# Turning scaled values in fp32 before they are rounded to bf16, and four fillers in place of ten around a turn

## Chip, cores and metric
One Trainium2 chip, eight cores. Each core computes one of eight sequences on its own; nothing is exchanged. The metric is the device time in microseconds of the slowest core, median of the runs shown. A core has TensorE (matmuls, written to eight PSUM banks of 128x512 fp32), VectorE, ScalarE, GpSimd and SyncE, which run their own instruction lists and meet by semaphores.

## What is computed
Four layers, each a cross attention and a feed-forward part, on x of 128 tokens by 128 features per sequence. The change touches two parts:

```python
# layer 2, feed-forward: weights and activations are quantised
def _act_quant(x):
    scale = 127.0 / jnp.clip(jnp.max(jnp.abs(x), axis=-1, keepdims=True), 1e-05)
    xq = jnp.clip(jnp.round(x * scale), -128.0, 127.0) / scale
    return x + jax.lax.stop_gradient(xq - x)
...
gate = jax.nn.silu(_bitlinear(x, w_gate))      # 128 -> 512
up = _bitlinear(x, w_up)                       # 128 -> 512
return _bitlinear(gate * up, w_down)           # 512 -> 128

# layer 3, attention: linear, 8 heads of 64
q = layer_norm(q, ln_q_g, ln_q_b)
q = jax.nn.softmax(q, axis=-1) * SCALE
k = jax.nn.softmax(k, axis=2)
ctx = jnp.einsum('bhnd,bhne->bhde', k, v)
out = jnp.einsum('bhnd,bhde->bhne', q, ctx)
out = layer_norm(out, ln_out_g, ln_out_b)
return out @ Wout
```

## The kernel before
All activations stay in SBUF. Each engine has one hand-written list of instructions in one order for the whole program: attention(0), experts(0), attention(1), experts(1), attention(2), bit_ffn(), linear_attention(), experts(2). A `wait_ge` in a list holds all that stands behind it on that engine. The loads are all issued at the start by SyncE; the last ones land by about 54 us.

Rounding is done with a magic number: adding MAGIC in fp32 rounds the sum to a whole number, and subtracting it again leaves the rounded value. On VectorE, `bit_ffn` finds the largest absolute value of the normed input (L1155), makes the scale (L1142, L1143), and writes xr = xn * scale + MAGIC in fp32 (L1157). A second instruction (L1158) subtracts MAGIC, clips at 127 and writes xq in bf16. TensorE turns xq (a transpose against the identity, L1622) into bank 4 as bf16, and VectorE copies it into xqT, clipping at -128 (L1166). Between the two, VectorE makes the two scales asc for the gate and up products (L1163, twice). Gate and up are L1626 and L1627; ScalarE applies Silu (L703), VectorE multiplies (L1172).

The product of 128x512, hh, is quantised in the same way in two halves of 256 columns: VectorE makes the first half of hr (L1176), ScalarE the second (L706); VectorE makes both halves of hq (L1180); TensorE turns four blocks of 128 (L1636) into banks 2 and 5; VectorE copies them to hqT (L1183, two halves); TensorE multiplies by the down weights (L1643).

In `linear_attention`, ScalarE makes qe, the exponential of q, in two halves (L717); TensorE turns it in four blocks (L1669); ScalarE copies the two halves of the turned qe out of the banks (L514, the helper that copies); TensorE multiplies by Bd, the context (L1676); VectorE divides by the softmax sums (L1215), whose reciprocal is L1212. The result is turned (L1683) and copied to o3T by ScalarE (L514, tile Km, whose memory it uses).

`keep_clock(n)` (L1462) issues n matmuls of ones by ones into bank 7, whose result nobody reads. There is a call of nine ahead of the turns of qe and one behind them, and others at the places where TensorE would have nothing else. An fp32 matmul is two records in the trace, a turn is one.

The trace names tiles by their memory: hr, qe, o3 and the scaled halves are all `early`.

Of the kernel before, what the change touches and what calls it, by code (L numbers as in the profile page):

```python
# [6 lines left out]
T, D = 128, 128  # L7
# [8 lines left out]
MAGIC = 1.5 * 2.0 ** 23  # L16
# [46 lines left out]
def build(nc, x_in, ctx_in, gens_in, consts_in, params_in, rows_in, moe0_in, moe1_in, moe2_in, out):  # L63
    fp32, bf16, f32r, u32 = mybir.dt.float32, mybir.dt.bfloat16, mybir.dt.float32r, mybir.dt.uint32
    ALU, ACT, AX = mybir.AluOpType, mybir.ActivationFunctionType, mybir.AxisListType
# [4 lines left out]
    with ctx:  # L70
        def sb(name, shape, dt=fp32):
            return ctx.enter_context(nc.sbuf_tensor(name, shape, dt))

        def sem(name):
            return ctx.enter_context(nc.semaphore(name))
# [36 lines left out]
        def row(name, lo=0, n=None):  # L112
# [3 lines left out]
        ident = sb("ident", [128, 128])[:]  # L116
        mask4 = sb("mask4", [128, HG])
        identb = sb("identb", [128, 128], bf16)
# [13 lines left out]
        xn = sb("xn", [T, 8, D])  # L132
# [76 lines left out]
        asc = sb("asc", [T, 6])  # L209
        hsc = sb("hsc", [T, 6])  # L210
        xr = sb("xr", [T, D])
        xq = sb("xq", [T, D], bf16)
        xqT = sb("xqT", [D, T], bf16)
        hgate, hh, hr = [late[:, INNER * k:INNER * (k + 1)] for k in range(3)]
        hq = sb("hq", [T, 512], bf16)
        hqT = sb("hqT", [128, 512], bf16)


# [24 lines left out]
        bank = [ctx.enter_context(nc.psum_tensor(f"bank{i}", [128, 512], fp32)) for i in range(8)]  # L243
# [39 lines left out]
            "tanh_ready")]  # L283
        wabs_ready, wtot_ps, wsc_ready, wscaled, wq_ready = [sem(n) for n in (
            "wabs_ready", "wtot_ps", "wsc_ready", "wscaled", "wq_ready")]
        xq_ready, xqT_ps, xqT_ready, asc_ready, gu_ps, gate_ready, scale_ready, hr_ready, hr_other, hq_ready, hqT_ps, hqT_ready, dn_ps = [sem(n) for n in (
            "xq_ready", "xqT_ps", "xqT_ready", "asc_ready", "gu_ps", "gate_ready", "scale_ready", "hr_ready", "hr_other", "hq_ready", "hqT_ps", "hqT_ready", "dn_ps")]
        linear_ps, kmax_ready, ekT_ready, ek_ready, v3_ready, ctx_copied, bd_ready, null_ready = [
            sem(n) for n in ("linear_ps", "kmax_ready", "ekT_ready", "ek_ready", "v3_ready", "ctx_copied",
                             "bd_ready", "null_ready")]  # L290
# [8 lines left out]
        HALVES = [slice(0, INNER // 2), slice(INNER // 2, INNER)]  # L299
        HEAD_HALVES = [slice(0, LH // 2), slice(LH // 2, LH)]  # L300
        HQT_BANKS = [2, 5]
# [441 lines left out]
        def _(dve):  # L743
            steps = [0]

            def link(ins):

                steps[0] += 1
                ins.then_inc(dchain, 1)
                dve.wait_ge(dchain, steps[0])  # L750
# [389 lines left out]
            def quant_scales(sc, guard, ready=None):  # L1140

                link(nc.vector.tensor_scalar(sc[:, 1:2], sc[:, 0:1], guard, 1.0 / 127.0, ALU.max, ALU.mult))  # L1142
                inverse = nc.vector.reciprocal(sc[:, 2:3], sc[:, 1:2])  # L1143
                if ready is None:
                    link(inverse)
                else:
                    inverse.then_inc(ready, 1)
                    dve.wait_ge(ready, 1)

            def bit_ffn():  # L1150


                layer_norm(5)
                dve.wait_ge(xn_ready, 6)
                link(nc.vector.tensor_reduce(asc[:, 0:1], xn[:, 5], AX.X, ALU.max, apply_absolute_value=True))  # L1155
                quant_scales(asc[:], 1e-5 * EPS ** 0.5)
                link(nc.vector.tensor_scalar(xr[:], xn[:, 5], asc[:, 2:3], MAGIC, ALU.mult, ALU.add))  # L1157
                nc.vector.tensor_scalar(xq[:], xr[:], MAGIC, 127.0, ALU.subtract, ALU.min).then_inc(xq_ready, 1)  # L1158

                dve.wait_ge(rstd_ready, 6)  # L1160
                dve.wait_ge(wsc_ready, 1)
                for k in range(2):
                    nc.vector.tensor_scalar(asc[:, 4 + k:5 + k], asc[:, 1:2], rstd[:, 5:6], wsc[:, 0, k:k + 1], ALU.mult,  # L1163
                                            ALU.mult).then_inc(asc_ready, 1)
                dve.wait_ge(xqT_ps, 1)
                nc.vector.tensor_scalar(xqT[:], bank[4][:].bitcast(bf16)[:, 0:T], -128.0, None, ALU.max).then_inc(xqT_ready, 1)  # L1166
                residual(2)
                dve.wait_ge(asc_ready, 2)
                dve.wait_ge(gu_ps, 2)
                for i, c in enumerate(HALVES):  # L1170
                    dve.wait_ge(gate_ready, i + 1)
                    last = nc.vector.scalar_tensor_tensor(hh[:, c], bank[1][:, c], asc[:, 5:6], hgate[:, c], ALU.mult, ALU.mult)  # L1172
                link(last)
                link(nc.vector.tensor_reduce(hsc[:, 0:1], hh, AX.X, ALU.max, apply_absolute_value=True))
                quant_scales(hsc[:], 1e-5, scale_ready)
                nc.vector.tensor_scalar(hr[:, HALVES[0]], hh[:, HALVES[0]], hsc[:, 2:3], MAGIC, ALU.mult, ALU.add).then_inc(hr_ready, 1)  # L1176
                nc.vector.tensor_scalar(hsc[:, 4:5], hsc[:, 1:2], wsc[:, 0, 2:3], None, ALU.mult)
                for i, c in enumerate(HALVES):
                    dve.wait_ge(hr_ready, 1) if i == 0 else dve.wait_ge(hr_other, 1)
                    nc.vector.tensor_scalar(hq[:, c], hr[:, c], MAGIC, 127.0, ALU.subtract, ALU.min).then_inc(hq_ready, 1)  # L1180
                for i, c in enumerate(HALVES):
                    dve.wait_ge(hqT_ps, i + 1)
                    nc.vector.tensor_scalar(hqT[:, c], bank[HQT_BANKS[i]][:].bitcast(bf16)[:, 0:256], -128.0, None,  # L1183
                                            ALU.max).then_inc(hqT_ready, 1)
                dve.wait_ge(dn_ps, 1)
                dve.wait_ge(x_ready, sums[0])
                link_x(nc.vector.scalar_tensor_tensor(x[:], bank[3][:, 0:128], hsc[:, 4:5], x[:], ALU.mult, ALU.add))
# [58 lines left out]
        def _(pe):  # L1246
# [211 lines left out]
            def keep_clock(n, ps=7):  # L1458


                for _ in range(n):
                    mm(bank[ps][:, 0:128], ones[:], ones[:], start=True, stop=True)  # L1462
# [156 lines left out]

            def bit_ffn():  # L1620
                pe.wait_ge(xq_ready, 1)
                nc.tensor.transpose(bank[4][:].bitcast(bf16)[:, 0:T], xq[:], identb[:]).then_inc(xqT_ps, 1)  # L1622
                keep_clock(1)
                pe.wait_ge(wq_ready, 2)
                pe.wait_ge(xqT_ready, 1)
                mm(bank[0][:], xqT[:], wq[:, 0, :], start=True, stop=True).then_inc(gu_ps, 1)  # L1626
                mm(bank[1][:], xqT[:], wq[:, 1, :], start=True, stop=True).then_inc(gu_ps, 1)  # L1627
                pe.wait_ge(turned_weights, 2)
                for j in range(BLOCKS):
                    block = wq_turned[:, 128 * j:128 * (j + 1)]  # L1630
                    last = mm(bank[6][:, 0:128], block, block, start=j == 0, stop=j == BLOCKS - 1)
                last.then_inc(gram_ps, 1)
                keep_clock(7)
                for j in range(4):
                    pe.wait_ge(hq_ready, j // 2 + 1)
                    last = nc.tensor.transpose(bank[HQT_BANKS[j // 2]][:].bitcast(bf16)[:, 128 * (j % 2):128 * (j % 2) + 128],  # L1636
                                               hq[:, 128 * j:128 * j + 128], identb[:])
                    if j % 2:
                        last.then_inc(hqT_ps, 1)
                pe.wait_ge(wq_ready, 3)  # L1640
                for j in range(4):
                    pe.wait_ge(hqT_ready, j // 2 + 1)
                    last = mm(bank[3][:, 0:128], hqT[:, 128 * j:128 * j + 128], wq[:, 2, 128 * j:128 * j + 128], start=j == 0,  # L1643
                              stop=j == 3)
                last.then_inc(dn_ps, 1)

            def linear_attention():
# [14 lines left out]
                for j in range(BLOCKS):  # L1662
                    last = mm(bank[6][:, 128:256], ones[:], gwo[:, j], start=j == 0, stop=j == BLOCKS - 1, skip_group_check=True)
                last.then_inc(lno_ps, 1)
                keep_clock(9)
                for j in range(BLOCKS):
                    cols = slice(128 * j, 128 * (j + 1))
                    pe.wait_ge(qe_ready, j // 2 + 1)
                    turned = nc.tensor.transpose(bank[QET_BANKS[j // 2]][:, cols], qe[:, cols], ident)  # L1669
                    if j % 2:  # L1670
                        turned.then_inc(qeT_ps, 1)
                keep_clock(1)
                pe.wait_ge(bd_ready, 2)
                for j in range(BLOCKS):
                    pe.wait_ge(qeT_ready, j // 2 + 1)
                    last = mm(bank[O3_BANKS[j // 2]][:, 128 * j:128 * (j + 1)], qeT[:, j], Bd[:, j], start=True, stop=True)  # L1676
# [10 lines left out]
                for j in range(BLOCKS):  # L1687
                    pe.wait_ge(o3T_ready, j // 2 + 1)
                    last = mm(bank[5][:, 0:128], o3T[:, j], gwo[:, j], start=j == 0, stop=j == BLOCKS - 1)
# [28 lines left out]
            for j in range(BLOCKS):  # L1718
                last = nc.tensor.transpose(bank[6][:, 128 * j:128 * (j + 1)], wq_centred[:, 128 * j:128 * (j + 1)], ident)  # L1719
# [100 lines left out]
```

## Time and profile before

| | us |
|---|---|
| median of 3 runs | 122.42 (122.26 to 122.43) |
| profiled execution | 122.73 |
| its span, slowest core (core 0) | 121.0 |
| spans of the eight cores | 119.7 to 121.0 |
| granted TensorE clock, all cores | 1.000 |

Busy on core 0: TensorE 111.0 us (92%), of which fillers 22.1; VectorE 71.1; ScalarE 63.1; GpSimd 27.2. TensorE's busy time includes fillers, so it doesn't tell what the end waits for. The chain of waits does: it goes back from the last instruction, at each step to what released it. A line of it is start, duration, what; "issue" is time in which an engine waited for nothing that the profile shows. In a timeline a line is start, duration, engine, line, operation, written tile, read tile, shapes, count, and in brackets the idle time ahead and what ended it. PE is TensorE's matmul, PEld its weight load, DVE VectorE, ACT ScalarE, POOL GpSimd.

### The profile page before, as it was taken

The numbers are of one execution on the slowest core, as the hardware profiler recorded it, in microseconds if no ns is written. First come the engines' busy times: TensorE is split into PE (matmuls) and PEld (weight loads), VectorE is DVE, ScalarE is ACT, GpSimd is POOL, SyncE is SP. The second block draws the span as 40 slices with busy tenths as digits, with TensorE's granted clock in tenths as the row PEclk, the third lists the DMA queues.
The fourth block names the chain that finished last, engine by engine and source line by source line (L and its number), as shares of the span: only waits on it lengthen the run. The fifth ranks groups of instructions, "written<-read, shape, count | busy, mean of one in ns | idle before, by whom it ended". The sixth has DMA issues, their size and how long they took to land.

```text
span 121.0 us, 2821 instructions; the slowest of 8 cores (119.7 to 121.0 us)
## 1 busy us (share of the span) xinstructions
PE 111.0 (92%) x1061; PEld 98.2 (81%) x1061; DVE 71.1 (59%) x256; ACT 63.1 (52%) x184; POOL 27.2 (22%) x54
## 2 busy tenths in 40 slices
PE   6989997999999999996999989978799998999992
PEld 6968985999987799784799956666679987999991
DVE  1348377534658688565389975976955665432141
ACT  4023823575428899892176276842700543585650
POOL 5129926284003000200960016101001003000000
DMA  2689999999999999710000000000000000000000
GB/s 43 117 234 203 253 235 322 319 325 321 298 356 328 323 315 324 285 76 0 0 0 5 3 0 3 5 0 0 0 0 5 0 0 0 0 5 3 0 0 24
DMA packets 4048, 14.31 MB, mean 118 GB/s; under 512 B 577, under 2 KB 1730, under 8 KB 3394
## 3 DMA queue, kind: packets, MB, share of 16 engines
q1 hardware_dynamic: 4034, 14.13, 38.1%
q8 instruction: 8, 0.13, 0.4%
q14 instruction: 6, 0.05, 0.1%
HBM read 14.06 MB, written 0.07 MB: 117 GB/s over the span
## 4 chain that ended last, share of the span: by engine, by line
PE 66%; DVE 16%; ACT 6%; DMA 4%; issue 4%; SPq 1%; POOLq 0%; POOL 0%; DVEq 0%
PE bank L1550 16%; PE bank L1569 12%; PE bank L1462 5%; PE bank L1338 5%; ACT hs L562 5%; DMA params<-params_in 4%; PE bank L1476 4%; PE bank L1292 2%; PE bank L1301 2%; DVE rinv L878 2%; DVE negmb L869 2%; PE bank L1325 1%; PE bank L1444 1%; PE bank L1256 1%; DVE bn L763 1%
## 5 line engine op out<-in xcount | busy, mean ns | idle before, releaser
L1462 PE MATMUL bank<-ones 128*128 128x128 f32 x144 | 22.1, 301 | 1.1 <-POOL ones L405 1.1
L1550 PE MATMUL bank<-xnT,moe 128*128 128x128 f32 x160 | 21.8, 278 | 0.3 <-DVE xnT L790 0.3
L1462 PEld LDWEIGHTS bank<-ones 128*128 128x128 f32 x144 | 20.4, 217 | 1.1 <-POOL ones L405 1.1
L1550 PEld LDWEIGHTS bank<-xnT,moe 128*128 128x128 f32 x160 | 19.5, 192 | 0.7 <-DVE xnT L790 0.7
L663 ACT ACTIVATE hs<-bank,moe 128x128 f32<-128x128 f32 x48 | 14.0, 369 | 8.2 <-PE bank L1550 8.2
L1569 PE MATMUL bank<-moe,hs 128*128 128x128 f32 x120 | 16.6, 278 | 0.0
L1569 PEld LDWEIGHTS bank<-moe,hs 128*128 128x128 f32 x120 | 14.8, 192 | 0.4
L399 POOL TENSOR_TENSOR rstd<-veps,neghalf 128x1 f32<-128x1 f32 x7 | 3.9, 558 | 38.5 <-DVE veps L776 32.8
L1021 DVE SCALAR_TENSOR_TENSOR acc<-bank,wgt,acc 128x128 f32<-128x128 f32 x16 | 5.6, 349 | 10.2 <-PE bank L1569 10.1
L514 ACT ACTIVATE early<-bank 128x384 f32<-128x384 f32 (+2 forms) x10 | 4.7, 480 | 5.9 <-PE bank L1719 1.7
L1476 PE MATMUL bank<-early 128*128 128x128 f32 x48 | 6.6, 281 | 0.0
L1476 PEld LDWEIGHTS bank<-early 128*128 128x128 f32 x48 | 5.8, 191 | 0.5 <-issue 0.4
L562 ACT ACTIVATE hs<-bank,negF 128x128 f32<-128x128 f32 x16 | 5.6, 402 | 0.4 <-DVE negF L921 0.4
L1301 PEld LDWEIGHTS bank<-qT,Km 32*128 32x128 f32 x96 | 5.0, 186 | 0.8 <-issue 0.5
L1301 PE MATMUL bank<-qT,Km 32*128 32x128 f32 x96 | 5.6, 275 | 0.0
L659 ACT ACTIVATE hg<-bank 128x256 f32<-128x256 f32 x8 | 3.1, 386 | 4.8 <-PE bank L1550 4.8
L606 ACT ACTIVATE Ex<-bank 128x512 f32<-128x512 f32 x8 | 4.5, 599 | 1.6 <-PE bank L1325 1.6
L1338 PE MATMUL bank<-Ex,Oz 128*32 128x128 f32 x96 | 5.3, 280 | 0.0
L869 DVE TENSOR_REDUCE negmb<-bank 128x4 bf16<-128x512 f32 x8 | 5.0, 684 | 0.4 <-PE bank L1292 0.4
L1338 PE MATMUL bank<-Ex,Vz 128*32 128x128 f32 x96 | 5.0, 273 | 0.0
L878 DVE RECIPROCAL rinv<-bank 128x128 f32<-128x128 f32 x3 | 2.9, 958 | 3.5 <-PE bank L1338 3.5
L403 POOL TENSOR_TENSOR rs<-ve,neghalf 128x1 f32<-128x1 f32 x2 | 1.1, 568 | 16.5 <-DVE ve L1196 9.6
(329 smaller groups left out, 217.8 us busy)
## 6 DMA issues: line engine op xcount, KB each, us to landing
moe<-moe_in SPq DMA_DIRECT2D x4, 1028.0 KB, 16.9
moe<-moe_in SPq DMA_DIRECT2D x4, 768.0 KB, 19.9
moe<-moe_in SPq DMA_DIRECT2D x4, 514.0 KB, 12.5
params<-params_in SPq DMA_DIRECT2D x1, 1100.0 KB, 11.6
params<-params_in SPq DMA_DIRECT2D x1, 802.0 KB, 8.1
params<-params_in SPq DMA_DIRECT2D x1, 768.0 KB, 10.0
params<-params_in SPq DMA_DIRECT2D x1, 455.0 KB, 5.6
early<-gens_in SPq DMA_DIRECT2D x1, 384.0 KB, 5.4
```

The lines of the kernel that those rows point to most:

```text
L514: copy = lambda dst, src: nc.scalar.activation(dst, src, ACT.Copy)
L562: last = nc.scalar.activation(Ein[:, T * h:T * (h + 1)], bank[S_BANKS[1][r]][:, T * (h % HG):T * (h % HG + 1)], ACT.Exp, bias=negF[:, h:h ...
L663: last = nc.scalar.activation(hs[:, e % RING, 128 * c:128 * (c + 1)], src[:, 128 * c:128 * (c + 1)], ACT.Gelu, bias=expert(m, e)[:, bias_a ...
L869: nc.vector.tensor_reduce(negmb[:, K // 2, HG * r:HG * (r + 1)], bank[S_BANKS[K][r]][:].rearrange("p (s t) -> p s t", s=HG), AX.X, ALU.max ...
L878: link(nc.vector.reciprocal(rinv[:], sums_at(K)))
L1021: nc.vector.scalar_tensor_tensor(into, down_at(m, e), w, x[:] if e == 0 else before, ALU.mult, ALU.add).then_inc(acc_done, 1)
L1301: mm(bank[ST_BANKS[K][r]][:, cols], Km[rr, cols], qT[rr, K // 2], start=first, stop=True, skip_group_check=True)
L1338: return mm(dst[tile], left, Ex[:, T * h:T * (h + 1)], start=first, stop=True, skip_group_check=True)
L1462: mm(bank[ps][:, 0:128], ones[:], ones[:], start=True, stop=True)
L1476: last = mm(bank[ps + a][:, 128 * k:128 * k + 128], left[:, 1 - a, k, :], right[:, a, k, :], start=True, stop=True)
L1550: last = mm(dst, expert(m, e)[:, cols], xnT[:, n], start=True, stop=True)
L1569: last = mm(down_at(m, e), left, right, start=c == 0, stop=c == CHUNKS[m] - 1)
```

## The change
In `bit_ffn`, xr and hr are turned themselves, in fp32 with MAGIC in them, and the copy out of the bank subtracts MAGIC, clips at 127 and writes bf16. xq, hq and their instructions and the semaphore hq_ready go. The clip at -128 goes too. TensorE waits for hr's halves directly. In `linear_attention`, four fillers stand ahead of the turns of qe instead of nine, and the one behind them goes.

```diff
-                link(nc.vector.tensor_scalar(xr[:], xn[:, 5], asc[:, 2:3], MAGIC, ALU.mult, ALU.add))
-                nc.vector.tensor_scalar(xq[:], xr[:], MAGIC, 127.0, ALU.subtract, ALU.min).then_inc(xq_ready, 1)
+                nc.vector.tensor_scalar(xr[:], xn[:, 5], asc[:, 2:3], MAGIC, ALU.mult, ALU.add).then_inc(xq_ready, 1)
...
-                nc.vector.tensor_scalar(xqT[:], bank[4][:].bitcast(bf16)[:, 0:T], -128.0, None, ALU.max).then_inc(xqT_ready, 1)
+                nc.vector.tensor_scalar(xqT[:], bank[4][:, 0:T], MAGIC, 127.0, ALU.subtract, ALU.min).then_inc(xqT_ready, 1)
...
                 for i, c in enumerate(HALVES):
-                    dve.wait_ge(hr_ready, 1) if i == 0 else dve.wait_ge(hr_other, 1)
-                    nc.vector.tensor_scalar(hq[:, c], hr[:, c], MAGIC, 127.0, ALU.subtract, ALU.min).then_inc(hq_ready, 1)
-                for i, c in enumerate(HALVES):
                     dve.wait_ge(hqT_ps, i + 1)
-                    nc.vector.tensor_scalar(hqT[:, c], bank[HQT_BANKS[i]][:].bitcast(bf16)[:, 0:256], -128.0, None,
-                                            ALU.max).then_inc(hqT_ready, 1)
+                    nc.vector.tensor_scalar(hqT[:, c], bank[HQT_BANKS[i]][:, 0:256], MAGIC, 127.0, ALU.subtract,
+                                            ALU.min).then_inc(hqT_ready, 1)
...
-                nc.tensor.transpose(bank[4][:].bitcast(bf16)[:, 0:T], xq[:], identb[:]).then_inc(xqT_ps, 1)
+                nc.tensor.transpose(bank[4][:, 0:T], xr[:], ident).then_inc(xqT_ps, 1)
...
                 for j in range(4):
-                    pe.wait_ge(hq_ready, j // 2 + 1)
-                    last = nc.tensor.transpose(bank[HQT_BANKS[j // 2]][:].bitcast(bf16)[:, 128 * (j % 2):128 * (j % 2) + 128],
-                                               hq[:, 128 * j:128 * j + 128], identb[:])
+                    pe.wait_ge(hr_ready if j < 2 else hr_other, 1)
+                    last = nc.tensor.transpose(bank[HQT_BANKS[j // 2]][:, 128 * (j % 2):128 * (j % 2) + 128],
+                                               hr[:, 128 * j:128 * j + 128], ident)
...
-                keep_clock(9)
+                keep_clock(4)
                 for j in range(BLOCKS):
...
                         turned.then_inc(qeT_ps, 1)
-                keep_clock(1)
                 pe.wait_ge(bd_ready, 2)
```

## Rows read from the trace of the kernel before

**Rows 1.** The page's first line.
```profile
span 121.0 us, 2821 instructions; the slowest of 8 cores (119.7 to 121.0 us)
```

**Rows 2.** Chain of waits, quantised stage: start, duration, what.
```profile
82.58 0.30 DVE xr L1157
82.90 0.24 DVE xq L1158
83.18 0.23 PE bank L1622
...
87.21 0.12 DVE hsc L1177
87.33 0.22 DVE hq L1180
87.60 0.30 PE bank L1636 x2
```

**Rows 3.** Chain of waits, linear attention, around the turns of qe.
```profile
94.01 2.01 PE bank L1462 x18
96.02 0.44 PE bank L1669 x4
96.46 0.22 PE bank L1462 x2
...
96.80 0.70 PE bank L1676 x4
97.59 0.81 DVE early L1215 x2
```

**Rows 4.** Timeline, 83.4 to 83.8 us, the copy to xqT.
```profile
83.22 0.27 DVE L1163 TENSOR_SCALAR asc<-asc,rstd,wsc 128x1 f32<-128x1 f32 x1
...
83.45 0.23 DVE L1166 TENSOR_SCALAR xqT<-bank 128x128 bf16<-128x128 bf16 x1
...
83.79 0.10 PEld L1626 LDWEIGHTS bank<-wq,xqT 128*128 128x128 bf16 x1 [0.29 <-issue]
```

**Rows 5.** VectorE's groups by shape: busy us, mean ns of one, idle before.
```profile
L1183 DVE TENSOR_SCALAR hqT<-bank 128x256 bf16<-128x256 bf16 x2 | 0.5, 292 | 0.1
...
L830 DVE COPY early<-bank 128x256 f32<-128x256 f32 x1 | 0.4, 424 | 0.3 <-PE bank L1497 0.3
...
L831 DVE COPY early<-bank 128x128 f32<-128x128 f32 x1 | 0.3, 280 | 0.0
```

**Rows 6.** Timeline, fp32 turns of o3 and the copy that waits for them.
```profile
98.07 0.33 PE L1683 MATMUL bank<-ident,early 128*128 128x128 f32 x1
...
98.55 0.39 ACT L514 ACTIVATE Km<-bank 128x256 f32<-128x256 f32 x1 [1.61 <-PE bank L1683]
```

**Rows 7.** Timeline, second half of hr, and the two copies to hqT.
```profile
86.86 0.60 ACT L706 ACTIVATE early<-early,magic,hsc 128x256 f32<-128x256 f32 x1 [0.49 <-DVE hsc L1143]
...
87.92 0.54 DVE L1183 TENSOR_SCALAR hqT<-bank 128x256 bf16<-128x256 bf16 x2
```

**Rows 8.** Timeline, exponentials of q, reciprocal, and copies of the turned qe.
```profile
94.67 0.42 ACT L717 ACTIVATE early<-early 128x256 f32<-128x256 f32 x1 [0.24 <-DVE early L1207]
...
95.01 0.42 ACT L717 ACTIVATE early<-early 128x256 f32<-128x256 f32 x1
...
96.18 0.20 DVE L1212 RECIPROCAL qh<-qh 128x8 f32<-128x8 f32 x1
...
96.27 0.66 ACT L514 ACTIVATE early<-bank 128x256 f32<-128x256 f32 x2 [0.85 <-PE bank L1669]
```

**Rows 9.** Timeline, the norm ahead of experts(2): its fillers and its turn.
```profile
99.98 1.73 PE L1462 MATMUL bank<-ones 128*128 128x128 f32 x14
...
102.00 0.33 PE L1256 MATMUL bank<-ident,xn 128*128 128x128 f32 x1 [0.29 <-DVE xn L784]
```

**Rows 10.** Timeline, the first fillers of the program.
```profile
1.06 4.21 PE L1462 MATMUL bank<-ones 128*128 128x128 f32 x18 [1.06 <-POOL ones L405]
```

**Rows 11.** Stretch: us, busy PE, PEld, DVE, ACT, POOL (count), granted clock, DMA.
```profile
86.90:88.30 1.40, 0.53 (x4) 0.23 (x4) 1.27 (x6) 0.72 (x2) 0.00 (x0) 1.00 0.00 0
```

More of the change, by code:

```diff
@@ L211, in build @@
         xr = sb("xr", [T, D])
-        xq = sb("xq", [T, D], bf16)
         xqT = sb("xqT", [D, T], bf16)
         hgate, hh, hr = [late[:, INNER * k:INNER * (k + 1)] for k in range(3)]
-        hq = sb("hq", [T, 512], bf16)
         hqT = sb("hqT", [128, 512], bf16)
@@ L285, in build @@
             "wabs_ready", "wtot_ps", "wsc_ready", "wscaled", "wq_ready")]
-        xq_ready, xqT_ps, xqT_ready, asc_ready, gu_ps, gate_ready, scale_ready, hr_ready, hr_other, hq_ready, hqT_ps, hqT_ready, dn_ps = [sem(n) for n in (
-            "xq_ready", "xqT_ps", "xqT_ready", "asc_ready", "gu_ps", "gate_ready", "scale_ready", "hr_ready", "hr_other", "hq_ready", "hqT_ps", "hqT_ready", "dn_ps")]
+        xq_ready, xqT_ps, xqT_ready, asc_ready, gu_ps, gate_ready, scale_ready, hr_ready, hr_other, hqT_ps, hqT_ready, dn_ps = [sem(n) for n in (
+            "xq_ready", "xqT_ps", "xqT_ready", "asc_ready", "gu_ps", "gate_ready", "scale_ready", "hr_ready", "hr_other", "hqT_ps", "hqT_ready", "dn_ps")]
         linear_ps, kmax_ready, ekT_ready, ek_ready, v3_ready, ctx_copied, bd_ready, null_ready = [
```

## The prediction
> **What bounds the kernel now.** I read the chain of waits first: it shows which engine each moment of the end waits for. Nothing outside the core does in the stretch of the change, 82.5 to 98 us; its weights landed long before. The chain is a relay in the quantised stage, VectorE to TensorE to VectorE: xr, then xq, then the turn of xq, and later the scaling, hq, the turn of hq and its copy out of the bank [rows 2]. In linear attention the chain runs through TensorE for another reason: the 18 passes of nine filler matmuls (an fp32 128x128 matmul is two records) stand on it for 2.01 us, then the four turns of qe, then two more filler passes, then the product with Bd [rows 3]. So I ask two things: is a link of the relay really shorter in the new form, and what comes last at the turns of qe once the fillers are gone. For that I went to the timeline of each stretch, whose starts are exact, and to the groups of VectorE by shape for prices. The sum is made on the profiled core, span 121.0 us [rows 1]. That execution took 122.73 us, 0.31 above the median of 122.42, and 1.73 lies outside the span; I take the difference found in the span off the median.
>
> **Quantised stage, input side.** Removed: xq (0.24 and the wait in front of it). Now xr ends at 82.88, xq at 83.14, the bf16 turn starts at 83.18 and takes 0.23 [rows 2]; VectorE copies out of the bank at 83.45 for 0.23, and the first gate matmul loads its weights 0.11 after that, at 83.79 [rows 4]. New: the turn can start 0.04 after xr, at 82.92. It is an fp32 turn. A single one takes 0.33 from rest [rows 6], so it ends at 83.25 and VectorE may start at 83.27. VectorE is free by then: its second asc instruction, now 83.22 to 83.49 [rows 4], stands 0.26 earlier in the queue and ends at 83.23. The copy out of the bank now reads fp32. VectorE's plain copy of 128x128 fp32 from a bank took 280 ns [rows 5] against 0.23 for the bf16 form [rows 4], so it ends at 83.55 and the matmul loads at 83.66. **Gain 0.13.** Bounds: if the fp32 form cost nothing more, the whole removal of 0.27 and a bit of queueing, 0.32; if the single turn took as long as a pair (0.48, below), minus 0.02.
>
> **Quantised stage, hidden side.** Removed: the two hq instructions. Now the first half of hr is ready at 87.21, hq ends at 87.55, two bf16 turns start at 87.60 [rows 2] and VectorE can copy at 87.92; its two copies run until 88.46 [rows 7]. New: two fp32 turns start at 87.26. A pair of them, from start to the start of the copy that waits for it, took 98.07 to 98.55, 0.48 [rows 6], where the bf16 pair took 0.32. So VectorE starts at 87.74, 0.18 earlier. But its copies are dearer: 128x256 from a bank is 424 ns in fp32 against 292 in bf16 [rows 5], 0.13 each and both in a row on the path. The first starts at 87.74; the second begins 0.38 later, which is how far apart two fp32 halves stand in the pair of L1215 (0.81 for two, [rows 3], less one of 0.42), and ends at 88.54 against 88.46 now. The second half of hr comes from ScalarE at 87.46 [rows 7]; its turns run from about 87.54 and end before 88.0, so 0.1 of cover is left and that half is not what comes last. **Loss 0.08.** Bounds: if the fp32 copy ran at the bf16 rate, a gain of 0.18; if the second pair is late by its cover and some, a loss of 0.2. I take the loss, since the row for 128x256 fp32 from a bank is as near as one can be but for the output's type.
>
> The Trainium skill ("VectorE: DVE Perf Modes", Why PSUM operands drop a tier) says that any PSUM operand caps the engine, and fp32 from it at the single rate; by it the bound at the bf16 rate is out and the loss stands. The 424 ns agree.
>
> **Linear attention.** Removed: five of nine fillers ahead of the turns of qe, and the one behind them. Each filler is two passes of 0.11, so 2.01 / 9 = 0.22 [rows 3]. Fillers now end at 96.02, but ScalarE has the first half of qe at 95.09 and the second at 95.43 [rows 8]: the turns wait for fillers, not for data. With four, the passes are through at about 94.9, and the exponentials come last. What is late next, step by step: first pair of turns at 95.14; its copy on ScalarE 0.48 later, at 95.62, with ScalarE free since 95.43; second pair from 95.48, ready at 95.96; the two copies, now 96.27 to 96.93 [rows 8] with 0.39 for one of that shape [rows 6], end at 96.01 and 96.35. The product with Bd starts now at 96.80 [rows 3], 0.14 after the end of the first copy (96.27 + 0.39 = 96.66), so then at 96.15. Its second half follows 0.4 later, behind a copy that is ready. **Gain 0.65.** Is it passed on? VectorE's product with 1/sum (L1215) starts at 97.59 [rows 3] and would start at 96.94; the reciprocal that it also needs ends at 96.38 [rows 8], 0.56 of slack. Behind it the work is a relay again: at the next norm the seven fillers run from 99.98 to 101.71 and the turn comes at 102.00 [rows 9], so fillers move with the chain and cover nothing. experts(2) then is dense TensorE work without a transfer to wait for. Bounds: 0.70 at most; if ScalarE's two copies both had to wait for the second pair of turns, the first would end at 96.35 and the gain would be 0.31.
>
> The xq and hq tiles, their semaphore and the second writer's wait on hr_ready cost nothing of their own. VectorE waits for hr nowhere now, and behind the removed waits stood only the copies priced above. No DMA and nothing on GpSimd's or SyncE's queue is moved past.
>
> **Sum:** 0.13 - 0.08 + 0.65 = 0.70 us. 122.42 - 0.70 = **121.7 us**. All bounds at once give gains from 0.09 to 1.20.
>
> **Rivals.**
> A, slower: the granted clock falls. The fillers are what TensorE does while others work. After the change it does four turns and no matmul from about 94.9 until 96.15, then 0.9 us of matmuls and again a relay. Price: at the start of the program 18 filler passes took 4.21 us [rows 10], against 2.01 for 18 at 94.01 [rows 3]: the level of 1.2 GHz against that of 2.4. If the fall came near 98 us and lasted as those 4.2 us did, half of it, 2.1 us, is lost at most, less where TensorE waits for others anyway; I take 1.5: 122.42 - 0.70 + 1.5 = 123.2. It decides from 1.4 us spent at the low level with TensorE on the path. Against it: 86.90 to 88.30 holds just the four bf16 turns and the granted clock stayed 1.00 [rows 11], a gap of the same length; for it: behind that gap fillers followed at once, here they don't. 9 in 100.
> The Trainium skill ("TensorE: Matmul & The Clock Gate", Part 1) says that the throttled clock is the default and that activity releases it; by it rival A is a real mechanism, and the trace agrees as far as its slow start.
> B, the quantised stage gives back more: turns late by their cover, and one ScalarE copy late. Sum -0.02 - 0.2 + 0.5 = 0.3: 122.1. For it: every price there is an engine's hand-over of 0.02 to 0.14. 13 in 100.
> C, the fp32 forms are as quick as the bf16 ones: 0.2 + 0.18 + 0.65 = 1.0: 121.4. Against it: 424 and 280 ns. 13 in 100.
> D, no change: something behind linear attention takes the gain back, as GpSimd's power for rstd or a table load of ScalarE, 122.4. Against it: the slack of 0.56 and fillers that end before their turn. 5 in 100.
>
> **How the numbers follow.** The forecast has 60 in 100: gains 0.5 to 0.9. The range 121.3 to 122.15 takes in it, most of B and most of C, and leaves out A, D and the tails. What can be told from no change here is about 0.2%, 0.25 us, so faster begins below 122.18: 60, C's 13 and 11 of B, 84 in 100. Same: D and the rest of B, 7. Slower: A, 9.
>
> **What would show it.** In the changed profile: the fp32 turn at L1622's place takes near 0.33 and starts right behind xr; xqT takes 0.28 and each hqT 0.42; the time from the scale (hsc) to the down matmul grows by up to 0.1; the turns of qe start 0.05 behind each half of the exponential, with TensorE idle ahead of them; L1215 starts 0.56 after the reciprocal's end at most. Wrong if: fillers still end after the exponentials, hqT takes 0.29, a core has a granted clock below 1.00 behind 95 us, or VectorE's L1215 waits for anything but the product.

## The result, and the profile after

The changed kernel takes 121.94 us (median of 6 runs, 121.44 to 122.09) against 122.43 (6 runs, 122.26 to 122.52) for the kernel before: ratio 0.9954, 95% interval 0.9944 to 0.9964, that is 0.56 us less by the ratio (0.44 to 0.69). The forecast was 121.7, in a range from 121.3 to 122.15. The profiled execution took 121.44 us, its longest span is 119.7, and all cores show a granted clock of 1.000. Ratios here and below leave out executions in which one die of four cores ran over 1% longer than the other at a lower clock, or that lay over 1.5% above the fastest of their kernel.

The chain of waits of core 0 in the changed kernel; its lines answer to [rows 2] and [rows 3] (L1616 is the turn of xr, L1163 the copy to xqT, L1173 the first half of hr, L1630 the turns of hr, L1177 the copies to hqT, L715 the exponential, L1663 the turns of qe, L512 the copy, L1669 the product with Bd, L1209 the product with 1/sum):
```profile
82.02 0.34 PE bank L1616
82.36 0.02 issue
82.39 0.30 DVE xqT L1163
...
85.86 0.36 DVE early L1173
86.22 0.04 issue
86.27 0.45 PE bank L1630 x2
86.72 0.02 issue
86.74 0.44 DVE hqT L1177
...
93.71 0.42 ACT early L715
94.14 0.04 issue
94.18 0.45 PE bank L1663 x2
94.63 0.02 issue
94.65 0.39 ACT early L512
95.05 0.14 issue
95.18 0.70 PE bank L1669 x4
...
95.97 0.81 DVE early L1209 x2
```
Two things are to be seen. xq and hq are gone and the turns start 0.04 to 0.06 behind xr and hr. And no filler (L1456 here) stands on the chain between the exponential and L1209, where [rows 3] had 2.01 and 0.22 us of them: the chain now goes through ScalarE's exponential.

The timeline of the same core, with what belongs to [rows 4], [rows 7] and [rows 8]:
```profile
81.68 0.28 DVE L1155 TENSOR_SCALAR xr<-xn,asc 128x128 f32<-128x128 f32 x1
...
82.39 0.29 DVE L1163 TENSOR_SCALAR xqT<-bank 128x128 bf16<-128x128 f32 x1
...
82.79 0.10 PEld L1620 LDWEIGHTS bank<-wq,xqT 128*128 128x128 bf16 x1 [0.41 <-issue]
...
86.74 0.76 DVE L1177 TENSOR_SCALAR hqT<-bank 128x256 bf16<-128x256 f32 x2 [0.41 <-PE bank L1630]
...
92.89 1.06 PE L1456 MATMUL bank<-ones 128*128 128x128 f32 x8
...
94.18 0.78 PE L1663 MATMUL bank<-ident,early 128*128 128x128 f32 x4 [0.24 <-ACT early L715]
...
95.22 0.20 DVE L1206 RECIPROCAL qh<-qh 128x8 f32<-128x8 f32 x1
```
The fillers start at 92.89 and the last of their eight records ends at 93.95; the turns come at 94.18, behind 0.24 in which TensorE waits for ScalarE. The copy to xqT takes 0.29 where it took 0.23, the pair to hqT 0.76 where it took 0.54.

Times from one core's span to another's can't be compared directly: in the profile of before, xr starts at 81.22 to 82.58 us on the eight cores, by what went on ahead of the change. So I measured stages, from the start of one VectorE instruction to the start of another. They are the same on all eight cores within 0.02, in every profile below that has the same code there and the full clock, and so hundredths can be read off one execution. Means over eight cores, in us:

| kernel | xr to product L1172 | L1172 to hr | hr to update of x L1187 | L1187 to L1215 | L1215 to the last write of x |
|---|---|---|---|---|---|
| before | 2.26 | 2.02 | 1.98 | 8.75 | 21.08 |
| changed | 2.16 | 2.02 | 2.02 | 8.10 | 21.08 |
| difference | -0.10 | 0 | +0.04 | -0.65 | 0 |

(The lines are those of the kernel before: L1172 is the product of gate and up, L1187 adds the quantised stage's result to x, L1215 is the product with 1/sum.) The sum is 0.71 us, and nothing of it is given back between L1215 and the end.

### The profile page after: what moved, and what is told of

It reads as the page before. It is cut to its first block, busy times and chain, and to the rows that moved or that the text cites. A ratio compares the mean times of both kernels' runs of the same rounds, so it can differ in the third digit from the quotient of the medians.

```text
span 119.7 us, 2794 instructions; the slowest of 8 cores (119.1 to 119.7 us)
## 1 busy us (share of the span) xinstructions
PE 109.9 (92%) x1049; PEld 96.9 (81%) x1049; DVE 71.0 (59%) x253; ACT 63.1 (53%) x184; POOL 27.2 (23%) x54
## 4 chain that ended last, share of the span: by engine, by line
PE 69%; DVE 17%; ACT 6%; issue 4%; POOL 1%; POOLq 1%; DVEq 0%
PE bank L1544 16%; PE bank L1563 12%; PE bank L1456 9%; PE bank L1332 5%; ACT hs L560 5%; PE bank L1470 4%; PE bank L1286 2%; PE bank L1295 2%; DVE rinv L876 2%; DVE negmb L867 2%; PE bank L1319 1%; PE bank L1250 1%; PE bank L1438 1%; POOL rs L401 1%; PE bank L1255 1%
## 5 line engine op out<-in xcount | busy, mean ns | idle before, releaser
L1456 PE MATMUL bank<-ones 128*128 128x128 f32 x132 | 20.5, 303 | 1.1 <-POOL ones L403 1.1
L1456 PEld LDWEIGHTS bank<-ones 128*128 128x128 f32 x132 | 19.0, 219 | 1.1 <-POOL ones L403 1.1
L1019 DVE SCALAR_TENSOR_TENSOR acc<-bank,wgt,acc 128x128 f32<-128x128 f32 x16 | 5.6, 349 | 10.2 <-PE bank L1563 10.1
L512 ACT ACTIVATE early<-bank 128x384 f32<-128x384 f32 (+2 forms) x10 | 4.8, 480 | 5.2 <-PE bank L1712 1.7
```

Of the source, the lines that this page charges most:

```text
L512: copy = lambda dst, src: nc.scalar.activation(dst, src, ACT.Copy)
L1019: nc.vector.scalar_tensor_tensor(into, down_at(m, e), w, x[:] if e == 0 else before, ALU.mult, ALU.add).then_inc(acc_done, 1)
```

## Experiments

Twelve kernels were run, in four groups; those of a group ran on one chip, with the kernel before among them. "Path theory" is the prediction's: the chain decides, and the granted clock plays no part. Its main rival is rival A, the clock.

### The parts alone, and no fillers at all ahead of the turns

Linear attention's part alone:
```diff
-                keep_clock(9)
+                keep_clock(4)
...
-                keep_clock(1)
                 pe.wait_ge(bd_ready, 2)
```


> Linear attention's part alone (four fillers ahead of the turns of qe, none behind); the quantised stage is as before. Path theory: from the update of x behind the down matmul (L1187) to L1215 it takes 8.09 us against 8.75 before, as in the changed kernel, so the span falls by 0.66 and the median by 0.5 to 0.7. Clock theory (fewer fillers let the granted clock of some cores dip, and the slowest core pays): the same trace where all cores show 1.000, but several of the timed runs list cores at 0.997 to 0.999, and the median falls by 0.3 to 0.5 only. Rival that the quantised stage brought the gain: no change of the median beyond 0.1.

Measured: 121.78 against 122.45, ratio 0.9942 (0.9925 to 0.9958). L1187 to L1215 is 8.10, and all else as before.

The quantised stage's part alone, all of the change's first part as in the diff and nine fillers and one as before:
```diff
-                nc.tensor.transpose(bank[4][:].bitcast(bf16)[:, 0:T], xq[:], identb[:]).then_inc(xqT_ps, 1)
+                nc.tensor.transpose(bank[4][:, 0:T], xr[:], ident).then_inc(xqT_ps, 1)
```


> The quantised stage's part alone (turns in fp32); nine fillers and one around the turns of qe as before. Path theory, by the two traces: input side 1.14 us from the start of xr to the gate matmul against 1.24, hidden side 2.02 from the start of hr to the update of x against 1.98, so 0.06 faster in sum, median within 0.15 of before. Clock theory: no core below 1.000, since no filler is gone. Rival that the fp32 turns are what costs the missing 0.2: the median is 0.1 to 0.3 above before.

Measured: 122.47, ratio 1.0002 (0.9991 to 1.0013). Its stages are 2.16 and 2.02, so 0.06 less on the path; a gain of 0.06 lies inside this interval (0.11 less to 0.16 more), as does none. The quantised part alone can't be told from no change.

The changed kernel again, in the same group:

> The changed kernel once more, beside its parts on one chip. Path theory: median 0.7 below before. Clock theory: 0.4 to 0.6 below, with some cores at 0.997 to 0.999 in most runs, and those cores among the longest of their run. If parts add up, its gain is that of the linear part alone plus that of the quantised part alone.

Measured: 121.87, ratio 0.9946 (0.9932 to 0.996). So the change is worth what its linear part is worth, within the intervals.

Its four fillers taken away as well:
```diff
-                keep_clock(4)
                 for j in range(BLOCKS):
```


> The changed kernel without the four fillers ahead of the turns of qe. Path theory: the exponentials come last already, so the path is that of the changed kernel, and the median is the same within 0.1. Clock theory: a longer stretch without matmuls, so more cores below 1.000, lower values than 0.997, and a median 0.2 to 1.5 above the changed kernel's; a core that dips shows slower filler or matmul records (0.22 us a pass and not 0.11) behind the turns of qe. Rival that the fillers still delay something: faster by 0.1 or more.

Measured: 121.84, ratio 0.9943 (0.9929 to 0.9956). L1187 to L1215 is 8.10 again. Its chain on core 0:
```profile
94.45 0.43 ACT early L715
94.88 0.04 issue
94.92 0.45 PE bank L1662 x2
95.38 0.02 issue
95.40 0.39 ACT early L512
95.79 0.14 issue
95.92 0.70 PE bank L1668 x4
```
It is that of the changed kernel link by link. The path theory holds: from four fillers to none nothing changes.

The clock theory of these runs, that few fillers let the clock dip and the slowest core pays, does not hold: it wanted 0.2 to 1.5 us more without the four fillers, and 121.84 stands against 121.87. Cores at 0.998 do appear (core 3 of the linear part alone, for one), but the stretches of that core read:
```profile
114.00:117.00 3.00, 3.00 (x30) 3.00 (x29) 1.56 (x5) 1.43 (x6) 0.00 (x0) 1.00 0.00 0
117.00:118.50 1.50, 0.57 (x6) 0.38 (x4) 0.42 (x2) 0.00 (x0) 0.00 (x0) 1.00 0.02 5
118.50:120.00 1.50, 0.00 (x0) 0.00 (x0) 0.00 (x0) 0.00 (x0) 0.00 (x0) 0.87 0.15 44
```
(us, busy of TensorE, its loads, VectorE, ScalarE, GpSimd with counts, granted clock, DMA.) The fall lies behind the last matmul, while the output is written. It slows nothing. On the five traced cores that show it, it begins 119.6 to 119.9 us into the span, behind a last matmul that ends at 117.5 to 117.7; a core whose span ends before that can't show it. A mean of 0.998 is no evidence of lost time until the stretch is known.

### Which fillers carried the gain

The change with five fillers ahead and one behind:
```diff
-                keep_clock(4)
+                keep_clock(5)
...
+                keep_clock(1)
                 pe.wait_ge(bd_ready, 2)
```


> The changed kernel with five fillers ahead of the turns of qe and one behind them. Path theory: five end before the first exponential, and the one behind ends before ScalarE's copy, so the stretch from the update of x to L1215 stays at 8.10 us, and all of the 0.66 came from the other four fillers. Rival that the filler behind the turns was part of the gain: 8.2 to 8.3, that is 0.1 to 0.2 of its 0.22 come back.

Measured: L1187 to L1215 takes 8.10 on all eight cores; ratio to before 0.9948 (0.9913 to 0.9983).

The kernel before, less only the filler behind:
```diff
-                keep_clock(1)
                 pe.wait_ge(bd_ready, 2)
```


> The kernel before, with only the filler behind the turns of qe taken away; nine stay ahead. Path theory: the product with Bd waits for ScalarE's first copy, so the stretch from the update of x to L1215 stays within 0.05 of 8.75 us, median as before. Rival (the chain of waits names the filler, 0.22 us): 8.6 or less and 0.15 faster.

Measured: 8.75; ratio 1.0006 (0.9974 to 1.0039). Its chain on core 0:
```profile
93.54 2.01 PE bank L1462 x18
95.55 0.23 PE bank L1669 x2
95.78 0.02 issue
95.81 0.39 ACT early L514
96.20 0.14 issue
96.33 0.70 PE bank L1675 x4
```
With the filler gone, the copy and the 0.14 behind it stand in its place. The chain of before named the filler behind the turns with 0.22 us ([rows 3]), and it was worth nothing: it ran beside ScalarE's copy, which was through no sooner. A chain of waits names one of two things that end together.

Seven ahead, none behind, on the kernel with the input side in fp32 (with three single fillers elsewhere, of which below):

> As the guarded kernel (input side in fp32, three single fillers in attention(1)), with seven fillers ahead of the turns of qe, none behind. Two questions. Dose: nine fillers give 8.75 us from the update of x to L1215, and each is 0.22 as long as fillers come last, so seven give 8.30; six or fewer should meet the floor of 8.10 that four, five and none showed. Rival that there is no such line and the exponentials' floor moves: 8.10 or 8.75. Fall of the clock near 51 to 54 us: should this chip show cores at 0.986 in the kernel before, theory has fewer of them here and a median up to 1.2 below before, rival as many. On a chip without them: 0.3 below before, less 0.1 for the three fillers.

Measured: 8.31 on all cores. The chain on core 0:
```profile
93.13 1.56 PE bank L1464 x14
94.70 0.23 PE bank L1675 x2
94.93 0.02 issue
94.95 0.39 ACT early L513
```
So the dose is: none 8.10, four 8.10, five 8.10, seven 8.31, nine 8.75. Between seven and nine a filler costs 0.22, its whole length. That line meets the floor of 8.10 at six, below which ScalarE's exponential is what comes last. No run has six; by the line, the seventh, eighth and ninth filler held all of the gain (3 x 0.22 = 0.66), and of the six fillers taken away three were free: the one behind (shown), the fifth (shown) and the sixth (an estimate from the line).

Five is what fits ahead of the first exponential: with five, they end at 93.91 and the exponential at 93.88. That a sixth should still be free comes from the hand-over. Behind fillers the copy starts 0.25 after the last of them (94.70 to 94.95 above); where the turns had to wait for the exponential, it starts 0.47 after they do (94.18 to 94.65 in the changed kernel). So the fillers may end 0.22 later, the length of one, before the copy is late.

### The hidden side

The change, with the hidden side as before:
```diff
-                    pe.wait_ge(hr_ready if j < 2 else hr_other, 1)
+                    pe.wait_ge(hq_ready, j // 2 + 1)
```
(and the rest of it: hq in bf16, its turn, its clip at -128.)

> The change without its hidden side: hq is written in bf16 and turned in bf16 again; the input side is turned in fp32, linear attention has four fillers ahead of the turns of qe and none behind. Path theory: from xr to the first VectorE product 2.16 us, from the start of hr to the update of x 1.98 (2.02 in the changed kernel), to L1215 8.10; 0.04 faster than the changed kernel in the span, not to be told by the medians, which should be 0.6 below before. Rival that hand-overs count and not copies: the hidden side takes 2.02 here too.

Measured: 1.98 from hr to the update of x, 2.16 on the input side, 8.10 in linear attention; ratio 0.9943 (0.9913 to 0.9973). The hidden side of the change costs 0.04 (2.02 less 1.98, on all eight cores); the medians can't show so little.

ScalarE copies the second half out of the bank:
```diff
+                act.wait_ge(hqT_ps, 2)
+                nc.scalar.activation(hqT[:, HALVES[1]], bank[HQT_BANKS[1]][:, 0:256], ACT.Identity,
+                                     bias=negmagic[:]).then_inc(hqT_other, 1)
```


> The changed kernel, with the second half of hqT copied out of its bank by ScalarE (Identity with bias of minus MAGIC, no clip, which the values don't need) in place of VectorE. If two fp32 copies in a row on VectorE are what makes the hidden side longer, ScalarE's copy (0.39 for the shape) runs beside the first one: the start of hr to the update of x takes about 1.91 us and not 2.02, 0.1 faster than the changed kernel. Rival that the fp32 turns themselves end too late: 2.02 or more, as the second half's turns come last on either engine.

Measured: 2.04, so slower by 0.02 and not faster by 0.1; ratio 0.9962 (0.9926 to 0.9998). The timeline of core 0:
```profile
86.21 0.60 ACT L706 ACTIVATE early<-early,magic,hsc 128x256 f32<-128x256 f32 x1 [0.48 <-DVE hsc L1147]
...
87.10 0.42 DVE L1182 TENSOR_SCALAR hqT<-bank 128x256 bf16<-128x256 f32 x1 [0.41 <-PE bank L1635]
87.40 0.47 ACT L714 ACTIVATE hqT<-bank,negmagic 128x256 bf16<-128x256 f32 x1 [0.42 <-PE bank L1635]
```
Neither theory had the reason whole. The second pair of turns is there at 87.38, 1.17 behind the start of hr (86.21), for its data came from ScalarE only at 86.81. VectorE would have begun its second copy at 1.22 (0.88 + 0.34), so the cover was 0.05, and ScalarE's copy with a bias takes 0.47 and not the 0.39 that I had taken from a plain one. It ends at 1.66 behind hr; VectorE's pair, in the changed kernel, ends at 1.64. So this copy on ScalarE is no gain. With one of 0.39 it would end at 1.58, 0.06 sooner (an estimate), and no more, for the data of the second half are only just there.

### The clock

The changed kernel without any filler behind attention(2), 36 of them in nine calls (beside the four calls of the cut below, one each of 1, 2, 4, 1 and 1):
```diff
-                keep_clock(7)
...
-            keep_clock(7)
             bit_ffn()
-            keep_clock(6)
             linear_attention()
-            keep_clock(7)
             experts(2)
```


> The changed kernel without any filler behind attention(2): none in the quantised stage, none in linear attention, none ahead of experts(2) (31 fewer of the change's calls). Clock theory, stronger than what rival A had: TensorE rests for most of 80 to 102 us, the granted clock of cores falls well below 0.99 and records behind it take twice as long, so the median is 1 us or more above the changed kernel. Rival that these fillers protect nothing here: cores stay at 1.000 between 80 and 105 us, the stages keep their 2.16, 2.02, 2.02 and 8.10 us, or get shorter where a filler stood ahead of a turn, and the median is within 0.2 of the changed kernel's or below.

Measured: 127.09 (125.74 to 127.69) against 122.38, ratio 1.039 (1.0347 to 1.0433). That is 4.7 us above the kernel before and some 5.2 above the changed kernel's 121.87, which is of another group and chip. (The 31 of the expectation is a miscount of the 36.) In the profiled execution, the fastest of the six, all eight cores show 0.944 to 0.972; in the slower ones some go down to 0.912, and no trace shows where. Stretches of core 6:
```profile
80.00:84.00 4.00, 1.94 (x15) 1.39 (x14) 2.61 (x12) 1.19 (x3) 0.55 (x1) 1.00 0.00 0
84.00:94.00 10.00, 6.40 (x25) 4.62 (x24) 5.67 (x19) 2.57 (x5) 0.55 (x1) 0.50 0.00 0
...
104.00:108.00 4.00, 4.00 (x24) 4.00 (x23) 1.68 (x11) 2.06 (x9) 0.00 (x0) 0.57 0.00 0
```
From 84 to 94 us the core stands at the level of 1.2 GHz, and again for part of 104 to 108, in experts(2), where TensorE has no idle time. L1187 to L1215 takes 9.2 to 10.2 us and not 8.10; xnT of the last norm to the last write takes 17.51 on four cores and not 15.88. Where the clock stood, the absence of fillers brought nothing (2.16 from xr on the five cores whose clock fell no sooner than about the end of that stretch; 2.02 from hr on two), so the fillers inside the quantised stage hid behind waits. Together the nine calls hold the clock: rival A's mechanism is real in this kernel, and the fillers are its guard. Which of the nine calls it takes was not tested. The four fillers ahead of the turns of qe are not needed as long as the others stand: without them the median was 121.84.

A fall of that kind had been in these programs all along, elsewhere. On the chip of the second group (five and one, nine and none, and the hidden side's two) most executions of every kernel have one to three cores at 0.986: 28 of 35 of the kernel before, 40 of 48 of the four kernels beside it. Core 7 of the kernel with the hidden side as before:
```profile
50.00:51.00 1.00, 1.00 (x9) 0.89 (x8) 0.17 (x1) 1.00 (x1) 0.00 (x0) 1.00 0.35 148
51.00:52.00 1.00, 1.00 (x10) 1.00 (x9) 0.51 (x1) 0.95 (x4) 0.00 (x0) 0.78 0.12 49
52.00:53.00 1.00, 1.00 (x6) 0.88 (x5) 1.00 (x3) 1.00 (x4) 0.00 (x0) 0.50 0.00 0
53.00:54.00 1.00, 1.00 (x21) 0.84 (x24) 0.37 (x1) 1.00 (x3) 0.00 (x0) 0.50 0.06 16
```
It falls at 51.6 us, 1.1 us behind the small matmuls of attention(1)'s temperature network (48.6 to 50.5), 30 us ahead of the change. That these matmuls are the cause was a guess. The executions of before with such a core have 122.73 to 123.52 us, those without 121.85 to 122.39: about 1 us, more than the whole change. On the chips of the first and third group no kernel that kept its late fillers had it. That is why the medians of the second group stand near 123, and its ratios have wide intervals; the stage times are free of it.

So three single fillers (`guard`) there, at waits of TensorE, into a part of a bank that nobody reads. The first kernel with them has the input side in fp32, the hidden side as before, and four fillers:
```diff
+                    pe.wait_ge(stat_ready, 3)
+                    guard(1)
                     pe.wait_ge(feat_ready, 2)
...
+                    guard(1)
                     pe.wait_ge(mlp_ready, 1)
...
+                    guard(1)
                     pe.wait_ge(mlp_ready, 2)
```


> Input side in fp32, hidden side as before, four fillers ahead of the turns of qe, none behind; and three single fillers in attention(1), between the small matmuls of the temperature network, each where TensorE waits for ScalarE or VectorE anyway. On a chip where cores show 0.986 (low level from about 51 to 54 us, before and after alike), theory: the small matmuls of that stretch are too little work to keep the clock, and the three fillers make cores at 0.986 rarer or end them, which gives back up to 1.2 us of median; their own price is 0 to 0.15. Rival that the fall comes from something else (the phase of the core): as many cores at 0.986 as in the kernel before. Where no core falls, the median is 0.5 to 0.75 below before, less the price of the three.

Measured: 121.77 against 122.38, ratio 0.9953 (0.994 to 0.9966), with no core at 0.986 in it or in the kernel before.

> The kernel before, with only the three single fillers in attention(1). If they cost nothing and no core falls below 0.99 on this chip, the median is as before within 0.1; each that delays the small matmuls adds up to 0.1. If cores of the kernel before show 0.986 here, this kernel should show fewer of them, and its median falls by up to 1.2. Rival: both shares are the same.

Measured: ratio 1.001 (1.0001 to 1.0019): the three cost about 0.1 us where no core falls. The chip of the run with seven fillers did show the fall: 5 of the 13 compared executions of the kernel before have a core at 0.986, none of the 12 of the guarded kernel has. Had the five fallen among the 25 by lot, all would be of the kernel before in 2.4 of 100 cases. That speaks for the guard, and is not proof: it is one chip and one comparison, and the guarded kernel there differs in the change's parts as well, all of them 30 us behind the fall. (The kernels of the second group that have the change's parts and no guard did fall.) Its ratio was 0.9943 (0.9915 to 0.9972) with seven fillers and so 0.2 us of the gain left lying. The guard and four fillers were not run on a chip that shows the fall, so whether that beats the change where it is needed is open. Where no core falls, its 0.9953 is no better than the 0.9946 of the changed kernel in the first group.

## Why the forecast came out as it did

The time lay in the range, it moved the way that was forecast, and by somewhat less (0.56 for 0.70). The mechanism, that fillers and not data held the turns of qe, was right, and the experiments bear it out. Step by step:

- **Input side**, forecast 0.13, measured 0.10. The load for the gate matmul comes 1.11 behind the start of xr, where it came 1.21 (83.79 - 82.58) and 1.08 was forecast. The turn started 0.34 behind the start of xr, as forecast. The copy came 0.37 behind the turn and not 0.35, and took 0.29 and not 0.28: the hand-over and the copy were sized too small.
- **Hidden side**, forecast 0.08 slower, measured 0.04. The first copy started 0.88 behind hr as forecast (86.74 - 85.86), with the 0.47 for the pair of turns against 0.48. The term mis-sized is the second copy: I took the distance of 0.38 from L1215, another instruction, which multiplies two tensors; the two copies stand 0.34 apart (0.76 less 0.42). These two steps erred by 0.03 and 0.04 and cancelled: 0.06 in place of 0.05. That the quantised stage's sum came out is luck.
- The Trainium skill ("VectorE: DVE Perf Modes", Why PSUM operands drop a tier) has VectorE read fp32 out of PSUM at the single rate. The trace agrees: 0.29 and 0.42 us for the fp32 forms, against 0.23 and 0.29 in bf16.
- **Rival C** needed the fp32 copies to take what the bf16 ones take, 0.23 and 0.29. They took 0.29 and 0.42, so it is out.
- **Linear attention**, forecast 0.65, measured 0.65, and each link of it: turns 0.05 behind the exponential, copy 0.47 behind the turns (0.48), product 0.14 behind the copy. L1209 starts 0.55 behind the end of the reciprocal (95.42 to 95.97), where 0.56 was forecast. The fillers behind attention(2) move with the chain, and 21.08 us behind it are unchanged, so rival D is out.
- **Rival A**: the mechanism is real, its place was not. What I held in its favour, that behind the gap no fillers follow at once, was not enough: even with none of the four the clock stood. I had priced one fall at 1.5 us. With all 36 fillers gone, the profiled execution lost 1.6 us from hr to L1215 on core 5 and 2.0 on core 6, and 1.6 more in experts(2) on each; the medians differ by some 5.2. One sign of being wrong was put too widely: "a granted clock below 1.00 behind 95 us" came up in timed executions of the changed kernel (0.997 to 0.999), and in some of the kernel before, and where a trace shows its place, it is the fall behind the last matmul, which costs nothing.
- **Rival B** (0.3) needed the cover to be used up; it was 0.05 of the forecast 0.1, and held.
- What the forecast had too high is the step from stages to the median. The stages say 0.71; the first comparison's interval ends at 0.69, the second's (0.49 to 0.83) and the linear part's hold theirs. The time is set by the slowest of eight cores, whose xr starts anywhere within 1.4 us; a shift of every core by 0.71 should pass through that in full, and three comparisons put it at 0.56, 0.66 and, for the linear part, 0.71 for its 0.65. I take the 0.15 of the first as scatter; no run isolates it, so that is not shown.

## What to carry to other kernels

A filler on the chain is worth its length only down to where the next wait lies: find that from the end of what the engine waits for next (here the first half of the exponential, at 95.09), count how many fit, and expect nothing from taking away those. Read off stage times between two instructions of one engine when a change is smaller than the scatter of the slowest core; they were good to 0.02 where medians were good to 0.15. When a cast is moved behind a turn, price the wider turn and the wider read out of the bank together with the instruction saved: here 0.27 saved came down to 0.10 on one side and to a loss of 0.04 on the other.

## What had not been expected

- With the same program, one to three of eight cores show a mean clock of 0.986 in many executions on two of the four groups' chips, which cost about 1 us; on the other two none ever did. Where traced (the second group's chip), the clock is at half between 50 and 55 us.
- Mean clocks of 0.998 and 0.999 came, in all five traced cores that show them, from behind the last matmul, and cost nothing.
- Without late fillers the clock stayed low for 10 us in a stretch in which TensorE was busy 6.4 of them (core 6, 84 to 94). On four cores it fell again in experts(2), on core 6 at about 104.5, when TensorE had been at work without a break since 103.7, behind 1.86 of idle time that ended at 102.5.
- ScalarE's copy of 128x256 fp32 from a bank took 0.47 us as Identity with a bias tile, and 0.39 as Copy without.
